# A recommendation tower: reordered last windows, reordered first window, a smaller table loaded first

### What does this kernel compute?

```python
e = jnp.stack([tbl_f[ids[:, f]] for f in range(26)], axis=1)     # (2048, 26, 128)
all_emb = jnp.concatenate([r_bottom_output[:, None, :], e], axis=1)
gram = jnp.einsum('bfd,bgd->bfg', all_emb, all_emb)
z = gram[:, _TRIU_I, _TRIU_J]                                    # 351 pairs
h = jnp.concatenate([z, r_bottom_output], axis=1)
h = jnp.maximum(h @ W_top1 + b_top1, 0.0)                        # 479 -> 512
h = jnp.maximum(h @ W_top2 + b_top2, 0.0)                        # 512 -> 256
y = h @ W_top3                                                   # 256 -> 1
```

### Which lines change?

1. The table order: index 7 (1,000 rows) is loaded, split and picked first, then 8 and 9 (1,250 rows each); before it was 8, 9, 7. Later picks keep the old order.
2. First window: the last turn comes after the last pick, and ScalarE's staging of tile 0 is cut otherwise: all but one hot column after the last but one pick, and one column after the last.
3. The last windows: the second half of `hidden1` of chunk 5 moves from the window before into tile 14's. Tile 15's first three turns stand between the two gram units of tile 14, a half of `hidden1` of chunk 6 between those of tile 15, and the steps of the last two chunks alternate. For that, ScalarE waits for gram unit 1 of tile 14 before it copies tile 15's first turn, and the first layer's output of the last chunk takes columns of its own.

```diff
--- before.py
+++ after.py
@@ -41,7 +41,7 @@
 AHEAD = [6, 7, 8]
 
 
-LOADED = [8, 9, 7, 4, 5, 6, 2, 3, 0, 1]
+LOADED = [7, 8, 9, 4, 5, 6, 2, 3, 0, 1]
 RAW_AT = ["E0", "E1", "E2", "HD", "GR", "HT", "WA", "WB", "HD", "WA"]
 
 
@@ -59,7 +59,8 @@
 
 FIRST = [(n, s, tiles) for n, s, tiles in blocks() if s == 0]
 FIRST.sort(key=lambda b: LOADED.index(b[0]))
-LATER = sorted([b for b in blocks() if b[1] > 0], key=lambda b: (b[1], LOADED.index(b[0])))
+LATE = [8, 9, 7, 4, 5, 6, 2, 3, 0, 1]
+LATER = sorted([b for b in blocks() if b[1] > 0], key=lambda b: (b[1], LATE.index(b[0])))
 PICKS = FIRST + LATER
 NPICK = len(PICKS)
 NFIRST = len(FIRST)
@@ -99,6 +100,12 @@
 
     at = P if c == LAST else 0
     return (c - 1 if c == LAST else c) % 2, slice(at, at + P * len(CHUNKS[c]))
+
+
+def hidden_columns(c):
+
+    at = P if c == LAST else 0
+    return slice(at, at + P * len(CHUNKS[c]))
 
 
 def columns_of(c):
@@ -210,6 +217,8 @@
 
             picks = [x for x in picks_from(t + 1) if t != 1 or x not in picks_from(2)[:2]]
             tower = tower_steps(t)
+            if t == NT - 3:
+                tower.remove(("hidden1", LAST - 3, 1))
             late = [x for x in tower if x[0] == "y"]
             tower = [x for x in tower if x[0] != "y"]
             steps = []
@@ -236,19 +245,18 @@
             steps = picks[:1]
             for k in range(len(rows) - 1):
                 steps += [picks[k + 1], rows[k]]
-            return steps + rows[-1:] + picks[NFIRST - 1:] + [("gram", 0, 0), first, ("gram", 0, 1), second]
+            return steps + picks[NFIRST - 1:] + rows[-1:] + [("gram", 0, 0), first, ("gram", 0, 1), second]
 
         def last_windows():
 
             c = LAST - 3
-            rows = turns(NT - 2)
-            steps = rows[:2] + [("hidden2", c, 0)] + rows[2:] + [("gram", NT - 2, 0), ("y", c, 0), ("gram", NT - 2, 1)]
-            rows = turns(NT - 1)
-            steps += rows[:3] + [("hidden1", c + 1, 0)] + rows[3:] + [("hidden1", c + 1, 1)]
-            steps += [("gram", NT - 1, 0), ("gram", NT - 1, 1)]
-            steps += [("hidden2", c + 1, 0), ("hidden1", c + 2, 0), ("y", c + 1, 0), ("hidden1", c + 2, 1),
-                      ("hidden2", c + 2, 0), ("y", c + 2, 0)]
-            return steps + [("hidden1", LAST, 0), ("hidden1", LAST, 1), ("hidden2", LAST, 0), ("y", LAST, 0)]
+            rows, next_rows = turns(NT - 2), turns(NT - 1)
+            steps = rows[:2] + [("hidden1", c, 1)] + rows[2:] + [("hidden2", c, 0), ("gram", NT - 2, 0)]
+            steps += next_rows[:3] + [("gram", NT - 2, 1), ("hidden1", c + 1, 0)] + next_rows[3:] + [("y", c, 0)]
+            steps += [("gram", NT - 1, 0), ("hidden1", c + 1, 1), ("gram", NT - 1, 1)]
+            steps += [("hidden2", c + 1, 0), ("hidden1", c + 2, 0), ("y", c + 1, 0), ("hidden1", c + 2, 1)]
+            return steps + [("hidden1", LAST, 0), ("hidden2", c + 2, 0), ("hidden1", LAST, 1), ("y", c + 2, 0),
+                            ("hidden2", LAST, 0), ("y", LAST, 0)]
 
         STEPS = first_window() + [x for t in range(1, NT - 2) for x in window(t)] + last_windows()
         STAGE_AFTER = {t: max([STEPS.index(("gram", t - 1, 1))] + [STEPS.index(("pick", p, 0)) for p in range(NPICK)
@@ -256,7 +264,7 @@
                        for t in range(1, NT)}
         FEAT = {x: k for k, x in enumerate(x for x in STEPS if x[0] in ("pick", "turn"))}
         WORK = {x: k for k, x in enumerate(x for x in STEPS if x[0] in ("gram", "hidden1", "hidden2", "y"))}
-        HI_AFTER = [("pick", NFIRST - 3, 0), ("turn", 0, NGROUP), ("pick", NFIRST - 1, 0)]
+        HI_AFTER = [("pick", NFIRST - 3, 0), ("turn", 0, NGROUP - 1), ("turn", 0, NGROUP)]
         ON_DVE = [x for x in WORK if x[0] == "hidden2" or x[0] in ("gram", "hidden1") and x[2] == 1
                   or x == ("hidden1", LAST - 2, 0)]
         ON_ACT = [x for x in WORK if x not in ON_DVE]
@@ -401,7 +409,7 @@
                 return copy(eng, ysb[:, x % 2, 0:n // Q], workP[:, b, 0:n // Q])
             for k in range(2):
                 o = 2 * y + k
-                dst = (h1T if kind == "hidden1" else h2T)[:, o, 0:n]
+                dst = h1T[:, o, hidden_columns(x)] if kind == "hidden1" else h2T[:, o, 0:n]
                 bias = (b1_sb if kind == "hidden1" else b2_sb)[:, o:o + 1]
                 src = workP[:, b, k * CN:k * CN + n]
                 if eng is nc.vector:
@@ -520,6 +528,8 @@
 
                 step = ("turn", t, g)
                 act.wait_ge(feat_full, FEAT[step] + 1)
+                if t == NT - 1 and g == 0:
+                    act.wait_ge(work_full, WORK[("gram", t - 1, 1)] + 1)
                 w = WIDTH[GATHERS.index((t, g))]
                 nc.scalar.copy(embT[:, :, GROUP * g:GROUP * g + w],
                                featP[:, feat_at(step), 0:w * P].rearrange("p (f b) -> p b f", f=w)
@@ -548,7 +558,7 @@
             def stage(t):
 
                 if t == 0:
-                    stage_picked(0, 4, 8).then_inc(emb_staged, 1)
+                    stage_picked(0, 6, 7).then_inc(emb_staged, 1)
                     return
                 stage_bottom(t)
                 first = EXTRA.get(t, 0)
@@ -582,7 +592,8 @@
                     read_pairs(act, LAST, range(2, 3))
                 if step == ("pick", NFIRST - 2, 0):
                     act.wait_ge(lo_ready, 3)
-                    stage_picked(0, 8, NHOT)
+                    stage_picked(0, 4, 6)
+                    stage_picked(0, 7, NHOT)
                     stage_bottom(0)
                 if step == ("pick", NFIRST - 1, 0):
                     stage(0)
@@ -699,7 +710,7 @@
                 for o in range(H2 // P):
                     acc = workP[:, work_at(step), o * CN:o * CN + n]
                     for k in range(H1 // P):
-                        last = nc.tensor.matmul(acc, w2_sb[:, k, o * P:(o + 1) * P], h1T[:, k, 0:n],
+                        last = nc.tensor.matmul(acc, w2_sb[:, k, o * P:(o + 1) * P], h1T[:, k, hidden_columns(c)],
                                                 start=k == 0, stop=k == H1 // P - 1)
                         if o == H2 // P - 1 and k == H1 // P - 1:
                             last.then_inc(work_full, 1)
```

### What did one profiled run look like?

One profiled execution on the slowest core, in us unless ns is written; L12 is line 12 of the kernel. 1 busy time (PEld: TensorE's weight loads), 2 busy tenths in 40 slices (PEclk: granted clock), 3 DMA queues, 4 the chain that ended last, 5 costly groups with the idle time before them and its releaser, 6 DMA issues.

```text
span 380.3 us, 12734 instructions
## 1 busy us (share of the span) xinstructions
PE 349.2 (92%) x5788; PEld 298.8 (79%) x5788; DVE 225.0 (59%) x181; ACT 129.4 (34%) x233; POOL 260.5 (68%) x280
## 2 busy tenths in 40 slices
PE   0997999999999999999999999999999999949885
PEld 0876888787888788888788878888888889849775
DVE  5899999995663855598364826667163635101121
ACT  2566424252423242052423324133334242324000
POOL 6777777777777777777777777777777777772000
PEclk9999999999999999999999999999999999977999
DMA  7993521763223522263222722226223622453130
GB/s 186 252 247 88 134 54 49 223 137 94 50 72 84 146 59 65 54 127 104 57 71 52 154 77 70 57 64 153 69 68 72 157 60 69 91 142 63 30 57 1
DMA packets 44742, 36.69 MB, mean 96 GB/s; under 512 B 33465, under 2 KB 38531, under 8 KB 44689
## 3 DMA queue, kind: packets, MB, share of 16 engines
q1 hardware_dynamic: 34310, 17.79, 20.2%
q0 software_dynamic: 8704, 17.84, 17.8%
q10 hardware_dynamic: 1675, 0.26, 0.4%
HBM read 29.67 MB, written 6.20 MB: 94 GB/s over the span
## 4 chain that ended last, share of the span: by engine, by line
PE 79%; DMA 7%; issue 5%; POOL 5%; SPq 2%; DVE 1%; ACT 0%; DVEq 0%
PE featP L633 17%; PE featP L634 16%; PE workP L666 14%; PE workP L687 11%; PE workP L702 8%; PE featP L649 7%; POOL rows L375 5%; PE workP L683 4%; DMA scratch<-gram 3%; DMA zT<-scratch 2%; PE idsP L606 2%; DMA rows<-table,idx_all 1%; SPq L287 1%; SPq L296 1%; PE workP L715 1%
## 5 line engine op out<-in xcount | busy, mean ns | idle before, releaser
L375 POOL DMA_INDIRECT rows<-table,idx_all x272 | 259.6, 954 | 83.6 <-issue 81.4
L446 DVE TENSOR_TENSOR onehot<-idsP,rowid 125x1536 fp32r<-125x1536 f32 (+4 forms) x112 | 185.7, 1712 | 30.1 <-PE featP L634 29.0
L633 PE MATMUL featP<-onehot,hot_hi 125*128 125x512 f32 (+2 forms) x400 | 144.4, 369 | 6.7 <-DVE hot_lo L461 6.0
L634 PE MATMUL featP<-onehot,hot_lo 125*128 125x512 f32 (+2 forms) x400 | 140.0, 358 | 0.0
L633 PEld LDWEIGHTS featP<-onehot,hot_hi 125*128 125x128 f32 x400 | 78.1, 195 | 16.8 <-DVE hot_lo L461 6.3
L634 PEld LDWEIGHTS featP<-onehot,hot_lo 125*128 125x128 f32 x400 | 78.2, 196 | 7.5
L666 PEld LDWEIGHTS workP<-embT 128*32 128x32 f32 x4096 | 47.4, 111 | 28.7 <-issue 26.1
L666 PE MATMUL workP<-embT 128*32 128x27 f32 x4096 | 57.9, 197 | 12.7 <-issue 7.6
L515 ACT COPY hotT<-featP 128x512 f32<-128x512 f32 (+3 forms) x49 | 22.7, 474 | 93.8 <-PE featP L634 93.7
L381 DVE COPY gram<-workP 128x432 f32<-128x432 f32 x16 | 9.7, 607 | 66.8 <-PE workP L666 63.6
L687 PE MATMUL workP<-zT,weights 126*128 126x256 f32 (+1 forms) x216 | 48.2, 359 | 0.8 <-DMA zT<-scratch 0.8
(11 more groups left out here) (33 smaller groups left out, 78.1 us busy)
## 6 DMA issues: line engine op xcount, KB each, us to landing
scratch<-gram SPq DMA_DIRECT2D x28, 189.0 KB
rows<-table,idx_all POOLq DMA_INDIRECT x272
zT<-scratch SPq DMA_DIRECT2D x21, 126.0 KB
weights<-table SPq DMA_DIRECT2D x3, 560.0 KB
embT<-table SPq DMA_DIRECT2D x2, 560.0 KB
botT<-bottom SPq DMA_DIRECT2D x8, 128.0 KB, 2.4
weights<-w SPq DMA_DIRECT2D x1, 1024.0 KB
scratch<-gram SPq DMA_DIRECT2D x6, 94.5 KB
```

What stands on the lines that cost most here:

```text
L375: nc.gpsimd.indirect_dma_start(rows[:, slot, m, :], None, tables[(COLD + HOT)[GROUP * g + m]], bass.IndirectOffsetOnAxis(ap=idx_all[:, k, ...
L446: nc.vector.tensor_tensor(onehot[:, j % 3, 0:hi - lo, 0:cols], idsP[0:HP, p % 2, 0:cols].unsqueeze(1).to_broadcast([HP, hi - lo, cols]), r ...
L633: nc.tensor.matmul(acc, hot_hi[n][:, c, :], columns, start=c == 0, stop=False)
L634: last = nc.tensor.matmul(acc, hot_lo[n][:, c, :], columns, start=False, stop=c == CUT[n] - 1)
```

### How long did it take before?

| | |
|---|---|
| profiled execution | 382.42 us, span 380.3 us |
| TensorE matmul / weight load busy | 349.2 us (92%) / 298.8 us |
| VectorE / ScalarE / GpSimd busy | 225.0 / 129.4 / 260.5 us |
| chain that ended last | PE 79%, DMA 7%, issue 5%, POOL 5% |
| picks, the two matmul lines | 144.4 + 140.0 us |
| gram matmuls | 57.9 us in 4,096 |

### What was predicted before the run?

The prediction priced TensorE's waits and clock, naming no single bound: start -0.8, issue gaps -3, clock -1, new waits +1, tail nothing, about -3.8 us in sum. It forecast 380.1 us, range 377.2 to 383.3.

### What happened to the run time?

The edit cost 1.3% of the run time.

The changed kernel takes 389.04 us (388.31 to 389.99) against 383.87 us before (a fourth execution is added to the three of the first section), a ratio of 1.0126 (95% interval 1.0069 to 1.0184): 5 us slower, where 3.8 us faster was forecast. The profiled execution has a span of 386.4 us, before 380.3. Medians here are over all executions of a kernel and ratios over the fast ones alone, without those in a slower state, so a ratio can differ by up to 0.25% from the quotient of the medians beside it.

A forecast was written before the change was run, and what follows sets the result against it.

The forecast's parts named there:

- the term for new waits: Last windows: the last tile's staging on ScalarE, ahead of its Gram with less TensorE work to cover it, costs about 1 us.
- strongest way to the other side: End: issue gaps merely move, last chunk's first layer waits 3 us for pairs, second layer stuck behind: 385 us; no own chance.
- The start: First window: smaller first table ends TensorE's subtract wait about 1 us sooner, gather wait goes, VectorE takes 0.6 back; net -0.8 us.
- The issue gaps: Gram products at the end: layers and turns between the units thin bursts that lose 7.6 us to issue; 3 us back.
- picture of bursts: Gram products at the end: two units close together lose TensorE time to issue; work between them should thin these bursts.
- The low clock: After the first issue gaps at the end the granted clock falls to 0.65; thinning the bursts gives 1 us back.
- The tail: Very end: last chunk's first layer moves ahead of the previous chunk's second; pair waits eat the covered eviction waits; net nothing.

### Why was the prediction wrong?

The change made the kernel slower, 389.04 us against 383.87 us, because of one load. A chunk is two tiles that pass the layers together. The change moved the second half of the first layer of chunk 5 behind the Gram product that closes chunk 6. On the SP queue the load of the bottom outputs for the last two tiles follows that half, which frees its buffer. So it came to stand behind the regrouping of chunk 6 through HBM: four writes, the wait until they have landed, three reads. It went out at 333.87 us in place of 316.66. ScalarE stood for 16.1 us at the staging of tile 14 (the copies that put a tile's vectors together), and TensorE, with the PSUM banks of its turns (the transposes of gathered rows) full, for 12.1 us. With nothing but a third buffer, which lets this load go early, the changed kernel took 381.84 us (ratio to before 0.9939 in place of 1.0126). With nothing but the late load, the old kernel took 394.14 us (1.0285).

The Trainium skill says, in "DMA: Bandwidth & Descriptors", section "Anatomy of one DMA — SWDGE (gpsimd) path", that the DMA engines do not wait on semaphores and that a wait for one happens on the issuing sequencer before dispatch. The section is about DMAs that GpSimd issues; the queue here is SP's. This trace agrees: the queue issued its last write by 327.87 us and nothing until the reads at 331.48 us, though the load behind them, whose buffer was free from 327.2 us, could have gone. With the load put ahead of the reads it went out at 328.28 us and the wait fell to 6.4 us.

**The failed step: the term for new waits, +1 us.** The prediction allowed 1 us for new waits and put it on one place, the staging of the last tile on ScalarE, with less TensorE work to cover it. That wait did not come: TensorE stood for 0.4 us before the last tile's Gram product, and the profile puts that down to issue. The wait came one tile earlier, at the staging of tile 14, and was 12.1 us. The prediction names neither the moved half nor the load that waits for it. It asked what the new order does to TensorE and ScalarE, and not what else a moved step releases: the list of steps orders more programs than these, and on the SP queue the same entry means "reload this buffer". Nor did its strongest way to the other side, priced at 385 us, come near: it named the last chunk's pairs, which cost TensorE 1.6 us in the trace, and not the bottom load.

**The start, forecast -0.8 us: its size held, without proof that it isn't zero.** The prediction let the first pick (a matmul that selects rows of a small table) start 1 us sooner, gave 0.6 us of it back to VectorE, and took away a wait of 1.4 us for a gather. In the trace the first pick starts at 8.33 us in place of 10.12, 1.8 us sooner, and the wait for the gather is gone; in return TensorE's waits for VectorE's one-hot matrices grow from 0.6 to 2.1 us. At the end of tile 13's last Gram unit TensorE is 4.3 us ahead; 3.5 us of that are the moved half layer, so 0.8 us are left. With only the start changed the kernel took 382.77 us against 383.46 (ratio 0.9972, 0.9940 to 1.0005).

**The issue gaps, forecast -3 us: right direction, size too small.** Issue gaps are idle time of TensorE, here inside the Gram products, for which the profile shows no wait. After 318 us they fell from 7.3 to 1.0 us, and they did not return when the stall was taken away (0.8 us). With only the start changed, and the end in its old order, they stayed at 7.4 us, so the new order of the end removed them. Why it does was not tried, but the traces have a hint that the prediction's picture of bursts lacks. The three gaps of over 1 us in the kernel before end at 338.48, 342.03 and 357.48 us. On the DMA queue that the profile calls "instruction" one load of 16 KB each has landed 1.4 to 1.6 us ahead of these ends (at 336.9, 340.7 and 356.0 us), and in the two other runs with the old end all six gaps of over 1 us end 1.2 to 1.5 us after such a load (most of the 45 loads of this queue pass without a gap). That TensorE waits there for its own instructions fits this, and is not shown.

```profile
338.48 0.63 PE L666 MATMUL workP<-embT 128*32 128x27 f32 x29 [2.82 <-issue]
342.03 0.86 PE L666 MATMUL workP<-embT 128*32 128x27 f32 x48 [1.37 <-issue]
...
357.48 1.07 PE L666 MATMUL workP<-embT 128*32 128x27 f32 x103 [1.69 <-issue]
```

**The low clock, forecast -1 us: the old dip went, a larger one came.** The old dip to a mean granted clock of 0.65 (340 to 350 us), behind the issue gaps, cost some 2.1 us: twelve turn matmuls took 2.82 us in place of 1.47, a half of the first layer 4.2 in place of 3.5. In the changed kernel, with 12.1 us without work, the clock was 0.60 in the mean from 330 to 340 us (mostly the lower level, 1.2 of 2.4 GHz) and 0.72 from 340 to 350. Eight turns took 1.97 us in place of 1.04 and the second layer of chunk 5 5.68 in place of 3.69, some 2.9 us. The second layer and the twelve turns before the change, and the second layer after it:

```profile
328.57 3.69 PE L702 MATMUL workP<-hidden,weights 128*128 128x256 f32 x16
332.10 1.47 PE L649 MATMUL featP<-ident,rows 128*128 128x128 f32 x12
...
342.82 2.82 PE L649 MATMUL featP<-ident,rows 128*128 128x128 f32 x12
```

```profile
341.44 5.68 PE L713 MATMUL workP<-hidden,weights 128*128 128x256 f32 x16
```

Added up from tile 13's last Gram unit to tile 15's, without the moved half: 12.1 + 2.9 paid, 6.3 + 2.1 got back, 6.6 us slower by the pieces and 5.5 us by the trace; 1.1 us stay unexplained. With the 0.8 us gained at the start and a tail that is 1.4 us longer (23.1 against 21.7 us from the last Gram unit to the end), the 5.5 us make the 6.1 us between the spans.

**The tail, forecast zero: open.** The prediction let new waits eat what the new order of the last steps saves. TensorE does wait there, 1.7 us for ScalarE and 1.6 us for the last pairs, and by the traces the tail is 1.4 us longer than before. Yet the old order of the last steps, tried with the third buffer, gave a ratio of 0.9949 beside 0.9939, which shows no difference.

**A bound that was overlooked.** My own correction failed as well: with the stall gone I expected 373 to 377 us, and 381.84 came. GpSimd issues 272 gathers, one every 1.25 us (0.94 busy, 0.30 to the next), and the last starts at 343.9 us, before, after and with the third buffer alike. With the third buffer TensorE comes early to the last turns and waits there for rows, 4.2 us in two waits, and its clock falls again (0.83 in the mean from 340 to 350 us). With four of the 272 gathers left out as well the last one started 4.9 us sooner, those waits vanished, and the kernel took 376.97 us (ratio 0.9884 beside 0.9939; 4.9 us less by the medians, 2.1 by the ratios). So the rows account for a part of what did not come back; how large a part is open. Before the change TensorE came to the last turns at about 350 us and the rows cost it nothing there. The last gather in the kernel before:

```profile
343.92 0.94 POOL L375 DMA_INDIRECT rows<-table,idx_all  x1 [0.30 <-issue]
```

### What carries over to other kernels?

When one list of steps drives several engines, follow a moved step in every engine's program: what each issues or frees at that entry, and what stands ahead of it in that queue. A load should be tied to the buffer that it needs and not be left behind a wait for something unrelated. And an engine that the profile shows 68% busy, as GpSimd here, can still set a floor: look at the pace of its instructions, from the first start to the last, before pricing a gain elsewhere.

### What was not expected of the hardware?

The profile books GpSimd's 0.30 us after each gather as idle, "issue", 81.4 us in 267 pieces, though no run shows it used: the pace stayed at 1.25 us a gather from 2.7 to 344.9 us in the kernel before. And one idle stretch of TensorE is paid twice: 12.1 us of waiting had some 2.9 us of low clock behind it.
